# Two depthwise convolutions on TensorE: from 4 lags of 32 channels to 8 lags of 16 channels with two output phases

## The chip, the cores and the metric

The kernel runs on all 8 cores of one Trainium2 chip, two of the 16 sequences on each core. The metric is the device time in microseconds of the slowest core.

## What is computed

A hybrid layer on x of shape 16 x 1024 x 256 in float32: a delta-rule attention block, a slot feed-forward block, a softmax attention, and the feed-forward block again. The change lies in the first block, and there in the two depthwise causal convolutions of v:

```python
v = silu(dw_causal_conv(h @ Wv, conv_v_w))          # 4 taps
local_out = dw_causal_conv(v, local_w)              # 7 taps per channel
mid_out   = dw_causal_conv(v, mid_w)                # 25 taps per channel
outs = [local_out, mid_out, delta_out, v]           # delta_out: delta rule over chunks of 32
feats = mean, var of each and the 6 pairwise products, per head of 64 channels
logits = MLP([h, feats]); out = sum(softmax(logits) * outs)  # then norm and Wo
```

The delta rule needs, for every chunk of 32 tokens, the inverse of a unit triangular matrix.

## The kernel before, in words

A core works through its two sequences one after the other. `sequence` (line 2487) calls a stage for each part, and a stage is a block: all five engines run their own instruction lists, order each other by semaphores, and meet at its end. The two stages that matter are `project_and_convolve` (line 536) and `delta_rule` (line 912). `setup` (line 114) runs once ahead of them; its GpSimd builds `k.stack` (line 205), the stationary matrices of the convolutions.

**The convolutions.** v is kept channel-major, 128 channels by 1024 tokens in two halves a. A depthwise convolution becomes a matmul whose 128 contraction rows are 4 lags (`SHIFTS`) of 32 channels (`CG`): the tile `rep` holds, for each group of 32 channels, four copies of v, each shifted by one token. Sixteen DMAs per half (line 599), issued by SP, make these copies straight from v in SBUF, each from 32 partitions to 32 partitions. A stationary tile of 128 x 32 (a diagonal of taps per lag) then gives 32 output channels; four groups go to the four column groups of the array, so that the output is channel-major, 128 channels by 512 tokens in a bank. The 25 taps take `MID_STEPS` = 7 steps and the 7 taps `LOCAL_STEPS` = 2 (`convolve_unit`, line 690, matmul at 697). ACT copies each bank out (`keep_unit` 792, `keep_local` 798); PE transposes the results to token-major (`turn_path`, line 702, at 709); ACT copies these into `mid_tm` and `local_tm` (`keep_path`, 804).

**What runs beside it.** DVE does the 4-tap convolutions of k, v and q (line 865), builds the chunk matrices A (885), and solves the triangular systems by substitution (lines 514 and 516, 62 instructions) on blocks that have gone through DRAM: SP writes A's blocks to `bounce` (607) and loads them as `block_a` (613). X, the inverse, goes out again (617) and comes back into `Xd` (624). ACT writes its transpose XT (848), in its own order behind the four copies of the mid path; SP writes that out (619), then issues 624, and the stage ends. In `delta_rule` SP loads it into `TT` (997), and PE needs both `Xd` and `TT`.

**The order on ACT at the front of the stage** is written out by hand: the squares of k (777), `silu(1, 0)` of v (773), `keep_rows(0)` (781), `silu(1, 1)`, two evacuations of q (763), the tanh of beta (824). DVE needs that tanh for `negd` and so for A; PE's second half of q, its transposes to token-major and then the convolutions come behind A.

**The scan.** `delta_rule` runs 10 steps in which six parts of neighbouring 128-token tiles overlap. At the end of a step ACT squares the local path of the next tile (`square_others`, 1197) and the delta output of the last one (1203), then begins the next step with the copies `AT5` (1213, 1214), `AT6` (1217), z (1224, 1225) and u (1228). PE makes u from r at 1067 and the state update from u at 1095. GpSimd multiplies the pairs of paths; DVE sums features per head (`feature_sums`, 956). Squares and sums of mid and v are made over all tiles at once, ahead of the scan (lines 833, 902, 1135, 1137, 1219).

Of the kernel before, what the change touches and what calls it, by code (L numbers as in the profile page):

```python
# [23 lines left out]
P = 128  # L24
# [9 lines left out]
SHIFTS, CG = 4, 32  # L34
GROUPS = D // CG
MID_STEPS = -(-MID // SHIFTS)
PAD = SHIFTS * (MID_STEPS - 1)
LOCAL_STEPS = -(-LOCAL // SHIFTS)
STACK_STEPS = MID_STEPS + LOCAL_STEPS
PATHS = 4  # L40
# [73 lines left out]
def setup(nc, w, k, ps, s, ff, io, x_first, ones_rows):  # L114

    with ExitStack() as tmp:
# [3 lines left out]
        taps = sb("su_taps", [P, STACK_STEPS * GROUPS])  # L120
        eye32 = sb("su_eye32", [P, CG])
# [24 lines left out]
        with nc.Block() as block:  # L146
            @block.sync
            def _(sp):
# [8 lines left out]
                for u in range(T // 2):  # L157
# [5 lines left out]
                     (taps, w["taps"]), (eye32, w["eye32"]),  # L163
# [8 lines left out]
                    (k.incl, w["incl"])]  # L172
# [15 lines left out]
                             ones[:].unsqueeze(1).to_broadcast([QROWS - NCOMB * AD, NBUF * GH, L])).then_inc(s.kept, 16)  # L188
                load(io.loaded, *late)
                sp.wait_ge(s.kept, 16)  # L190
# [3 lines left out]
            def _(pool):  # L194
# [10 lines left out]
                nc.gpsimd.tensor_tensor(k.stack[:], bc(taps[:], CG),  # L205
                                        eye32[:].unsqueeze(1).to_broadcast([P, STACK_STEPS * GROUPS, CG]),
# [286 lines left out]
def early_features(m):  # L493

    return m.prob[:].rearrange("p n c -> p (n c)").rearrange("p (t f h) -> p t f h", t=T, h=H)


def substitution_tensors(m, TT):

    def two_squares(flat):  # L500
        both = flat.rearrange("p (s i j) -> p s i j", i=CHUNK, j=CHUNK)
        return both[:, 0], both[:, 1]

    return (*two_squares(TT.rearrange("p t n -> p (t n)")[:, 0:2 * CHUNK * CHUNK]),
            *two_squares(m.local_tm.rearrange("p t d -> p (t d)")))


def substitute(nc, dve, settle, tensors, columns):

    block_a, product, X, _ = tensors  # L510
# [11 lines left out]
def project_and_convolve(nc, k, m, rep, pre, A, TT, bounce, ps, s, lc, io, stored, stored_before, dr):  # L522
# [7 lines left out]
    BEHIND = 2 * (3 + L) + 2  # L530
    sq = [channel_major(m.local_tm), accs[2]]
    local_cm = pre[:].rearrange("p i a l -> p (i a l)")[:, BEHIND:BEHIND + HALVES * L].rearrange("p (a l) -> p a l", a=HALVES)
# [11 lines left out]
    tensors = substitution_tensors(m, TT)  # L544
    block_a, product, X, _ = tensors
    XT = block_a
    LOCAL_BANKS = (2, 3, 4, 5)
    scratch = T // 2
# [10 lines left out]
    def out_cm(a, col, n):  # L559

        r, c = 4 * a + col // D, col % D
        return k.xn[:, r:r + n // D, 0:D] if n >= D else k.xn[:, r, c:c + n]

    units = [(a, n) for a in range(HALVES) for n in range(NB)]
# [4 lines left out]
    with nc.Block() as block:  # L569
        @block.gpsimd  # L570
        def _(pool):

            nc.gpsimd.memset(rep[:, :, 0:PAD + SHIFTS - 1], 0.0).then_inc(s.padded, 1)

            pool.wait_ge(s.rows_ps, 1)
            nc.gpsimd.memset(X, 0.0).then_inc(s.unit, 1)
            pool.wait_ge(s.unit, 1)
            nc.gpsimd.memset(X.rearrange("p i j -> p (i j)")[:, 0:CHUNK * CHUNK:CHUNK + 1], 1.0).then_inc(s.unit, 1)
# [5 lines left out]
            pool.wait_ge(s.rep0, 16 * SHIFTS * (P // CG))  # L584
            pool.wait_ge(s.rep1, 16 * SHIFTS * (P // CG))
            nc.gpsimd.memset(Xd[:], 0.0).then_inc(lc.zeroed, 1)
            pool.wait_ge(lc.inverse, 1)
            nc.gpsimd.memset(TT[:, scratch // 2:scratch], 0.0).then_inc(lc.zeroed, 1)
            pool.wait_ge(lc.turned, T)
            nc.gpsimd.memset(TT[:, scratch:], 0.0).then_inc(lc.zeroed, 1)  # L590

        @block.sync
        def _(sp):

            def copies(a, shifts):
                sp.wait_ge(s.silu, HALVES + a + 1)
                for sh in shifts:
                    for g in range(P // CG):
                        sp.dma_start(rep[CG * sh:CG * (sh + 1), a * (P // CG) + g, PAD + sh:PAD + L],
                                     vT[CG * g:CG * (g + 1), a, 0:L - sh]).then_inc((s.rep0, s.rep1)[a], 16)  # L600

            sp.wait_ge(s.padded, 1)
            copies(0, range(SHIFTS))
# [26 lines left out]
        def _(pe):  # L630
# [59 lines left out]
            def convolve_unit(u, bank, first, end):  # L690

                a, n = units[u]
                for j in range(first, end):
                    lag = SHIFTS * (j - first)
                    for g in range(P // CG):
                        gg = a * (P // CG) + g
                        last = nc.tensor.matmul(  # L697
                            ps[CG * g:CG * (g + 1), bank, :], k.stack[:, j * GROUPS + gg, :],
                            rep[:, gg, PAD + n * BANK - lag:PAD + (n + 1) * BANK - lag],
                            start=(j == first), stop=(j == end - 1))  # L700
# [1937 lines left out]
```

## Time and profile before

| | |
|---|---|
| median of 3 runs | 922.01 us (921.21 to 922.29) |
| the profiled execution, its own time | 923.75 us |
| its span, slowest core (0) | 922.0 us, granted clock 0.967 |
| spans of the 8 cores | 908.1 to 922.0 us |
| PE / DVE / ACT / POOL busy | 851.6 / 591.7 / 456.2 / 241.7 us |
| convolution matmuls (line 697), both sequences | 576 records, 63.0 us |

One matmul of float32 operands shows as two records; a float32 transpose shows as one. The two sequences show the same pattern in the changed stages, the second about 444 us behind the first, so one of them is shown. In the timelines a row merges instructions of one line; the bracket at its end is the idle time before it and what ended that.

### The profile page before, as it was taken

To read this page: it belongs to the slowest core of one execution; us is meant where nothing else is said; L and a number is where in the kernel's file an instruction comes from. 1 tells how busy PE (TensorE), PEld (TensorE's weight loads), DVE (VectorE), ACT (ScalarE), POOL (GpSimd) and SP (SyncE) were. 2 spreads that over 40 slices of the span, in tenths; PEclk is the share of its full clock that TensorE was granted. 3 is DMA by queue.
4 is the path that set the end of the run, shared out by engine and by line. 5 is a ranking of instruction groups with operands and counts; after the bars stand their busy time and mean duration, and the time that the engine had idled before them with its cause. 6 is when DMAs were issued, how large, how long until landed. Compare 5 with 4: busy or idle time off the path is not lost. (4 is left out here: it accounts for less than half of the span.)

```text
span 922.0 us, 21941 instructions; the slowest of 8 cores (908.1 to 922.0 us)
## 1 busy us (share of the span) xinstructions
PE 851.6 (92%) x9135; PEld 486.7 (53%) x9135; DVE 591.7 (64%) x1203; ACT 456.2 (49%) x971; POOL 241.7 (26%) x412
## 2 busy tenths in 40 slices
PE   6899899898899999999998989999989999999987
PEld 3453488637564444535655346873656554544455
DVE  2988557627575888853559855771655578887335
ACT  4472545243425477675436454532542436677641
POOL 2220545205134122232002025540330322332110
PEclk9899899999989999999989988999998999999999
DMA  8473400000102255000015521000000135320001
GB/s 189 140 166 64 86 2 2 1 1 1 46 0 76 69 71 73 5 2 2 1 47 110 119 71 17 2 1 1 0 1 1 36 98 81 48 28 3 2 1 47
DMA packets 52034, 39.47 MB, mean 43 GB/s; under 512 B 31493, under 2 KB 44741, under 8 KB 51929
## 3 DMA queue, kind: packets, MB, share of 16 engines
q1 hardware_dynamic: 51935, 38.07, 18.9%
q8 instruction: 72, 1.18, 0.6%
q14 instruction: 27, 0.22, 0.1%
HBM read 11.58 MB, written 5.32 MB: 18 GB/s over the span
## 5 line engine op out<-in xcount | busy, mean ns | idle before, releaser
L2095 DVE TENSOR_REDUCE sa_nm<-ps 128x2 f32<-128x1024 f32 (+4 forms) x160 | 172.8, 1113 | 30.2 <-PE ps L2053 29.6
L2171 ACT ACTIVATE pre<-ps 128x512 f32<-128x512 f32 (+3 forms) x384 | 159.4, 492 | 56.9 <-PE ps L2053 54.8
L2053 PE MATMUL ps<-sa_qs,sa_ks 99*32 99x512 bf16 (+3 forms) x1536 | 105.5, 329 | 5.7 <-ACT pre L2171 3.4
L2053 PE MATMUL ps<-sa_ks,sa_qs 96*32 96x512 bf16 (+3 forms) x1536 | 100.9, 327 | 4.8 <-DVE sa_nm L2095 3.5
L2179 POOL TENSOR_SCALAR_AFFINE_SELECT pre<-pre 128x256 f32<-128x256 f32 x128 | 52.2, 409 | 176.1 <-ACT pre L2171 174.0
L2192 PE MATMUL ps<-pre,sa_va 128*17 128x512 f32 (+3 forms) x768 | 78.8, 486 | 1.3 <-POOL pre L2179 0.9
L2053 PEld LDWEIGHTS ps<-sa_qs,sa_ks 99*32 99x32 bf16 x1536 | 39.9, 95 | 70.0 <-ACT pre L2171 46.6
L386 PE MATMUL ps<-identb 128*128 128x512 bf16 x257 | 65.7, 398 | 0.0
L697 PE MATMUL ps<-rep,stack 128*32 128x512 f32 x576 | 63.0, 593 | 0.0
L2053 PEld LDWEIGHTS ps<-sa_ks,sa_qs 96*32 96x32 bf16 x1536 | 40.5, 96 | 35.3 <-DVE sa_nm L2095 16.9
L2053 PE MATMUL ps<-causal,identb 128*32 128x128 bf16 x1024 | 52.2, 220 | 0.0
L963 POOL TENSOR_TENSOR A<-paths 128x256 f32<-128x256 f32 x44 | 31.3, 739 | 65.6 <-DVE paths L1180 65.6
L697 PEld LDWEIGHTS ps<-rep,stack 128*32 128x32 f32 x576 | 18.3, 110 | 41.6 <-issue 41.5
L386 PEld LDWEIGHTS ps<-identb 128*128 128x128 bf16 x257 | 25.7, 105 | 25.4 <-issue 4.5
L981 POOL TENSOR_TENSOR dr_squares<-paths 128x256 f32<-128x256 f32 x48 | 33.6, 732 | 0.0
L2053 PEld LDWEIGHTS ps<-causal,identb 128*32 128x32 bf16 x1024 | 29.5, 97 | 5.0
L340 POOL TENSOR_TENSOR rstd<-vare,mhalf 128x2 f32<-128x2 f32 x24 | 16.8, 698 | 55.4 <-DVE vare L332 55.4
L865 DVE SCALAR_TENSOR_TENSOR paths<-pre,cw,paths 128x1024 f32<-128x1024 f32 x24 | 30.5, 1283 | 0.6
L2283 PE MATMUL ps<-xnT,wqkvT 128*128 128x512 f32 x64 | 28.5, 598 | 2.3 <-PEq L1661 2.3
L514 DVE TENSOR_TENSOR pre<-paths,pre 128x31 f32<-128x31 f32 (+15 forms) x62 | 21.3, 344 | 7.8 <-DMA pre<-bounce 5.8
L1174 DVE COPY dr_s<-ps 64x128 f32<-64x128 f32 x28 | 8.1, 289 | 27.3 <-PE ps L1095 26.9
L2192 PEld LDWEIGHTS ps<-pre,sa_va 128*17 128x17 f32 x768 | 18.1, 97 | 14.1 <-DVE sa_o L2201 3.0
(372 smaller groups left out, 1689.5 us busy)
## 6 DMA issues: line engine op xcount, KB each, us to landing
sa_qs<-sa_parts SPq DMA_DIRECT2D x48, 64.0 KB, 2.6
sa_ks<-sa_parts SPq DMA_DIRECT2D x48, 64.0 KB, 2.6
sa_qs<-sa_parts SPq DMA_DIRECT2D x24, 128.0 KB, 5.4
sa_ks<-sa_parts SPq DMA_DIRECT2D x24, 128.0 KB, 5.9
rep<-paths SPq DMA_DIRECT2D x16, 128.0 KB, 2.4
out_y<-x SPq DMA_DIRECT2D x8, 256.0 KB, 2.3
rep<-paths SPq DMA_DIRECT2D x16, 127.9 KB, 3.2
rep<-paths SPq DMA_DIRECT2D x16, 127.8 KB, 3.2
```

What stands on the lines that cost most here:

```text
L386: nc.tensor.matmul(scratch, k.identb[:, 0:P], k.identb[:], start=True, stop=True)
L514: settle(nc.vector.tensor_tensor(product[:, rows, solved], X[:, j:j + 1, solved].to_broadcast(shape), block_a[:, rows, j:j + 1].to_broadca ...
L697: last = nc.tensor.matmul(ps[CG * g:CG * (g + 1), bank, :], k.stack[:, j * GROUPS + gg, :], rep[:, gg, PAD + n * BANK - lag:PAD + (n + 1) ...
L865: ins = nc.vector.scalar_tensor_tensor(acc[:, a, :], src[:, j:j + L], k.cw[:, tap, a, j:j + 1], acc[:, a, :], ALU.mult, ALU.add)
L963: eng.tensor_tensor(with_delta[:, t % 2, 1 + n, :], m.delta_tm[:, t, :], paths[n][:, t, :], ALU.mult).then_inc(s.d_products, 1)
L981: nc.gpsimd.tensor_tensor(squares[:, t0 % 2, 1 + n, :], paths[i][:, t0, :], paths[j][:, t0, :], ALU.mult).then_inc(s.products, 1)
L2053: last = nc.tensor.matmul(out[CG * q:CG * (q + 1)], weights[:, CG * q:CG * (q + 1)], moving, start=start, stop=stop, skip_group_check=True)
L2095: nc.vector.tensor_reduce(nm[:, g % 2, op.c, op.t, op.j:op.j + op.heads], cols, AX.X, ALU.max, negate=True).then_inc(s.slot_free, 1)
L2171: nc.scalar.activation(pt[:, gs % 2, j, off:BANK], ring_bank(ring_use(gs, j))[:, off:], ACT.Exp, scale=RATIO).then_inc(s.ring_out, 1)
L2179: nc.gpsimd.affine_select(block, block, [[0, 2], [1, P]], ALU.is_ge, 0.0, base=0, channel_multiplier=-1).then_inc(s.masked, 1)
L2192: last = nc.tensor.matmul(ps[2 * AD * j:2 * AD * j + AD + 1, SUM_BANK, off:BANK], va[:, kt, g * GH + j, :], pt[:, gs % 2, j, off:BANK], st ...
L2283: last = nc.tensor.matmul(ps[:, u, :], k.wqkvT[:, c, i * D + a * P:i * D + (a + 1) * P], k.xnT[:, c, n * BANK:(n + 1) * BANK], start=(c == ...
```

## The change

A contraction row is now one of 8 lags of 16 channels, and an output column is one of 2 output phases (even and odd tokens) of 16 channels. The moving operand covers 512 tokens of one phase, which is the whole sequence. `MID_STEPS` becomes 4 and `LOCAL_STEPS` 1, over 16 groups.

- `rep` is filled in two hops: ACT writes v a second time, split by phase (`silu_in_phases`, two instructions), SP writes that to a DRAM tensor `phased`, and one DMA per group of 16 channels reads it back with an outer dimension of 32 rows (16 channels x 2 phases), 4 shifts and 512 tokens: 256 KB to all 128 partitions.
- A bank now holds 64 channels with both phases as 128 rows. ACT's `spread` copies each bank out twice with a per-partition mask of 0 and 1 into every second token column; `turn_path` is a real matmul with that as stationary operand and a selection matrix `sel` of 64 columns as moving operand, which adds the two phases and turns to token-major.
- The order on PE becomes convolve 0 and 1, sums of squares, turn 0, pick, convolve 2, turn 1, convolve 3, turn 2, turn 3. XT is behind all of `keep_path` on ACT.
- The tensors of the substitution move to other memory, so that `block_a` waits for two of DVE's convolutions instead of three and the last local copies no longer wait for X.
- New waits: SP holds the reads of `phased` until its write has landed; ACT waits for both writes ahead of `spread(0)`, and for the second pick ahead of `keep_path(0)` (which overwrites the rows the pick reads); PE waits for `keep_path(0)` ahead of convolve 3. GpSimd zeroes `Xd` after the transposes of v instead of after all copies, and the rest of `pre` after PE's last turn.
- Squares and sums of mid and v move into the scan: `square_others` covers three paths (128 x 768), the sums cover two paths and six products. The three wide reduces and two wide squares over all tiles go; the sum of v stays.

```diff
-SHIFTS, CG = 4, 32
+SHIFTS, PHASES = 8, 2
...
-            def copies(a, shifts):
-                sp.wait_ge(s.silu, HALVES + a + 1)
-                for sh in shifts:
-                    for g in range(P // CG):
-                        sp.dma_start(rep[CG * sh:CG * (sh + 1), a * (P // CG) + g, PAD + sh:PAD + L],
-                                     vT[CG * g:CG * (g + 1), a, 0:L - sh]).then_inc((s.rep0, s.rep1)[a], 16)
+            def write_phased(a):
+                sp.wait_ge(lc.split, a + 1)
+                sp.dma_start(phased[a, :, :, LATE:].rearrange("c r (q d) -> c r q d", d=D),
+                             in_phases[a].rearrange("p (r q) d -> p r q d", r=PHASES)).then_inc((lc.phased0, lc.phased1)[a], 16)
+            def copies(a):
+                sp.wait_ge((lc.phased0, lc.phased1)[a], 16)
+                row = LATE + LP
+                for g in range(P // CHANS):
+                    sp.dma_start(rep[:, a * (P // CHANS) + g, PAD:],
+                                 bass.AP(phased.tensor, (a * P + g * CHANS) * PHASES * row,
+                                         [[row, PHASES * CHANS], [1, SHIFTS // PHASES], [1, LP]]))\
+                        .then_inc((s.rep0, s.rep1)[a], 16)
...
-            copies(1, range(1))
             sp.wait_ge(s.blocks_out, 16 * BLOCKS)
-            sp.wait_ge(s.conv, 3 * HALVES)
+            sp.wait_ge(s.conv, 2 * HALVES)
             sp.dma_start(block_a, bounce[0].rearrange("b g r c -> (b g) r c")).then_inc(lc.blocks, 16)
-            copies(1, range(1, SHIFTS))
+            copies(1)
...
+            def convolve(b):
+                for c, (first, end) in enumerate(((0, MID_STEPS), (MID_STEPS, STACK_STEPS))):
+                    for j in range(first, end):
+                        lag = SHIFTS // PHASES * (j - first)
+                        for i in range(BANK_GROUPS):
+                            g = BANK_GROUPS * b + i
+                            weights = k.stack[:, (j * GROUPS + g) * PHASES:(j * GROUPS + g + 1) * PHASES, :]
+                            last = nc.tensor.matmul(
+                                ps[CG * i:CG * (i + 1), CONV_BANKS[b][c], :], weights.rearrange("p r n -> p (r n)"),
+                                rep[:, g, PAD - lag:PAD + LP - lag], start=(j == first), stop=(j == end - 1))
+            def turn_path(b):
+                for c in range(2):
+                    pe.wait_ge(lc.kept, 2 * b + c + 1)
+                    for t in range(T):
+                        last = nc.tensor.matmul(ps[:, TURNED_BANKS[b][c], t * CH:(t + 1) * CH],
+                                                spread_of(c, b)[:, t * P // D, col:col + P], k.sel[:, 0:CH], ...
...
+                    for r in range(PHASES):
+                        last = nc.scalar.activation(spread_of(c, b)[:, :, r::PHASES],
+                                                    ps[:, CONV_BANKS[b][c], :].rearrange("p (r d) -> p r d", d=D // PHASES),
+                                                    ACT.Copy, scale=k.sel[:, CH + r:CH + r + 1])
...
+            silu_in_phases(0)
             silu(1, 0)
...
             keep_rows(0)
+            silu_in_phases(1)
             silu(1, 1)
             evacuate(2, 0)
...
-                    nc.scalar.activation(squares[:, t % 2, 0, :], m.local_tm[:, t, :], ACT.Square).then_inc(s.square, 1)
+                    nc.scalar.activation(squares[:, t % 2, 0:3, :], m.paths[:, 0:3, t, :], ACT.Square).then_inc(s.square, 1)
...
-                        feature_sums(5, squares[:, t0 % 2], t0, 4).then_inc(s.summed, 1)
+                        feature_sums(3, squares[:, t0 % 2], t0, 6).then_inc(s.summed, 1)
```

In `setup`, `stack` grows from 72 x 32 to 160 x 16 columns, `sel` is loaded, and SP writes the zero columns of `phased` with two small DMAs.

## Rows read from the trace of the kernel before

**Rows 1.** Timeline of PE, convolution stage of the first sequence: start, length, line, operation, tiles, count

```profile
64.29 12.22 PE L697 MATMUL ps<-rep,stack 128*32 128x512 f32 x112
...
77.19 9.62 PE L697 MATMUL ps<-rep,stack 128*32 128x512 f32 x88
86.74 1.06 PE L660 MATMUL ps<-pick,paths 128*128 128x8 f32 x8
...
97.31 1.97 PE L709 MATMUL ps<-ident,xn 128*128 128x128 f32 x16
99.11 1.91 PE L709 MATMUL ps<-ident,pre 128*128 128x128 f32 x16
```

**Rows 2.** Timeline of ACT, same stage

```profile
47.46 1.04 ACT L773 ACTIVATE paths<-paths 128x1024 f32<-128x1024 f32 x1
49.14 0.60 ACT L781 ACTIVATE x<-ps 128x512 f32<-128x512 f32 x1 [0.64 <-PE ps L652]
50.12 1.06 ACT L773 ACTIVATE paths<-paths 128x1024 f32<-128x1024 f32 x1 [0.39 <-DVE paths L865]
51.08 1.07 ACT L763 ACTIVATE pre<-ps 128x512 f32<-128x512 f32 x2
52.04 0.20 ACT L824 ACTIVATE beta<-ps 128x32 f32<-128x32 f32 x1
...
99.93 2.01 ACT L848 ACTIVATE pre<-paths 128x1024 f32<-128x1024 f32 x1
```

**Rows 3.** Timeline of DVE, same stage

```profile
52.34 0.18 DVE L880 TENSOR_SCALAR beta<-beta 128x32 f32<-128x32 f32 x1 [0.57 <-ACT beta L824]
...
93.80 0.19 DVE L516 TENSOR_TENSOR paths<-paths,pre 128x31 f32<-128x31 f32 x1
```

**Rows 4.** Timeline of SP's DMA queue, same stage

```profile
48.58 10.19 SPq L599 DMA_DIRECT2D rep<-paths  x16
58.81 2.87 SPq L607 DMA_DIRECT2D bounce<-A  x4
...
65.80 0.50 SPq L613 DMA_DIRECT2D pre<-bounce  x1
...
101.96 0.33 SPq L619 DMA_DIRECT2D bounce<-pre  x1
```

**Rows 5.** DMA issues by tiles, whole span: count, KB each, us to landing

```profile
bounce<-paths SPq DMA_DIRECT2D x2, 512.0 KB, 2.6
```

**Rows 6.** Busy time by stretch, 32 to 35 us: engines, PE clock, DMA share, GB/s

```profile
32.00:35.00 3.00, 1.05 (x5) 0.46 (x4) 2.37 (x5) 0.39 (x1) 0.29 (x1) 1.00 1.02 395
```

**Rows 7.** Timeline of PE, end of the span

```profile
901.75 3.79 PE L1696 MATMUL ps<-ffb_alpha,xn 128*128 128x64 f32 x32 [1.10 <-DVE ffb_alpha L1826]
```

**Rows 8.** Timeline of the delta rule's scan, second sequence, one step: ACT

```profile
587.94 0.40 ACT L1197 ACTIVATE dr_squares<-paths 128x256 f32<-128x256 f32 x1
588.25 0.41 ACT L1203 ACTIVATE A<-paths 128x256 f32<-128x256 f32 x1
588.78 0.27 ACT L1213 ACTIVATE dr_at<-ps 32x128 f32<-32x128 f32 x1
...
590.36 0.39 ACT L1228 ACTIVATE dr_u<-ps 128x256 f32<-128x256 f32 x1
```

**Rows 9.** Timeline of PE, the same step

```profile
588.10 0.65 PE L1042 MATMUL ps<-ident,A 128*128 128x128 f32 x4
...
589.04 1.10 PE L1067 MATMUL ps<-dr_r,pre 128*128 128x64 f32 x8
...
590.79 0.71 PE L1095 MATMUL ps<-dr_u,k_tm 128*128 128x128 f32 x4
```

**Rows 10.** Timeline of DVE, the same step

```profile
587.05 0.86 DVE L1155 SCALAR_TENSOR_TENSOR dr_r<-ps,negd,x 128x64 f32<-128x64 f32 x4 [0.34 <-PE ps L1022]
```

**Rows 11.** Timeline of POOL, setup

```profile
25.04 4.07 POOL L205 TENSOR_TENSOR stack<-su_taps,su_eye 128x2304 f32<-128x2304 f32 x1
```

**Rows 12.** Timeline of DVE, setup

```profile
25.11 4.46 DVE L246 TENSOR_SCALAR wo<-su_wo,su_onorm,su_mixw 128x256 f32<-128x256 f32 x2
```

More of the change, by code:

```diff
@@ L493, in early_features, with substitution_tensors, square @@
 def early_features(m):
[L495 to L505, printed above, removed]
+    return m.prob[:].rearrange("p n c -> p (n c)")[:, 0:T * H].rearrange("p (t h) -> p t h", h=H)
+SQUARE = CHUNK * CHUNK
+BLOCK_A = 2 * (3 + L) + 2
+PRODUCT = BLOCK_A + SQUARE
+def substitution_tensors(k):
+    def square(flat, first):
+        return flat[:, first:first + SQUARE].rearrange("p (i j) -> p i j", j=CHUNK)
+    flat = k.pre[:].rearrange("p i a l -> p (i a l)")
+    return square(flat, BLOCK_A), square(flat, PRODUCT), square(k.x1[:].rearrange("p t d -> p (t d)"), SQUARE)
 def substitute(nc, dve, settle, tensors, columns):
-    block_a, product, X, _ = tensors
+    block_a, product, X = tensors
     for j in columns:
@@ L688, in gram @@
                 last.then_inc(s.gram, 1)
[L690 to L700, printed above, removed]
-                return last
@@ L703, in turn_path @@
-            def turn_path(c, some):
-                for v in some:
-                    pe.wait_ge(*((lc.tm, v + 1) if c else (s.tm, T)))
-                    for j in range(2):
-                        for aa in range(HALVES):
-                            tile = slice((2 * v + j) * P, (2 * v + j + 1) * P)
-                            last = nc.tensor.transpose(ps[:, v, j * D + aa * P:j * D + (aa + 1) * P],
-                                                       local_cm[:, aa, tile] if c else out_cm(aa, tile.start, P), k.ident[:])
+            def convolve(b):
[8 more added lines that the diff above has]
+                                rep[:, g, PAD - lag:PAD + LP - lag], start=(j == first), stop=(j == end - 1))
+                    last.then_inc(lc.conv, 1)
@@ L830, in _ @@
             silu(2, 0)
-            act.wait_ge(s.tm, T)
-            nc.scalar.activation(m.ev[:], m.v_tm, ACT.Square).then_inc(lc.square, 1)
             silu(2, 1)
@@ L1057, in _ @@
                             for above, below in ((B0, B1), (B2, B3)):
-                                last = nc.tensor.matmul(y5[below, h], AT5[above, t1 % 2, h, below], Xd[above, t1 * H + h, 0:C],
+                                last = nc.tensor.matmul(y5[below, h], AT5[above, t1 % 2, h, :], Xd[above, t1 * H + h, 0:C],
                                                         start=(h == 0), stop=True, skip_group_check=True)
@@ L1205, in _ @@
                 square_others(0)
-                for i in range(2):
-                    nc.scalar.activation(m.feats[:, :, (3 * i + 1) * H:(3 * i + 2) * H], early_features(m)[:, :, i, :], ACT.Copy)
+                nc.scalar.activation(m.feats[:, :, 2 * H:3 * H], early_features(m), ACT.Copy)
                 for t0, t1, t2, t3, t4, t in steps:
@@ L2484, with sequence @@
 }
-def sequence(nc, k, ps, s, stacked, bounce, ones_rows, stored, stored_before, store, load):
+def sequence(nc, k, ps, s, stacked, bounce, phased, ones_rows, stored, stored_before, store, load):
     with ExitStack() as first:
@@ L2579, in lags @@
     def lags(w, taps, steps):
-        padded = np.zeros((D, SHIFTS * steps), w.dtype)
-        padded[:, :taps] = w[:, ::-1]
-        return padded.reshape(GROUPS, CG, steps, SHIFTS).transpose(3, 1, 2, 0).reshape(P, steps * GROUPS)
+        padded = np.zeros((PHASES, D, SHIFTS * steps), w.dtype)
+        for r in range(PHASES):
+            padded[r, :, PHASES - 1 - r:PHASES - 1 - r + taps] = w[:, ::-1]
+        by_row = padded.reshape(PHASES, GROUPS, CHANS, steps, SHIFTS)[..., ::-1].reshape(PHASES, GROUPS, CHANS, steps, -1, PHASES)
+        return by_row.transpose(2, 5, 4, 3, 1, 0).reshape(P, steps * GROUPS * PHASES)
     def rows(v, n):
```

221 lines of the change are left out of this document (112 added, 109 removed).

## The prediction

> **What bounds the kernel now.** The page of the profile names PE, busy for most of the span. But that share is an average, and the change touches one stage and the scan behind it, so I read these two in timelines, engine by engine. In the convolution stage [rows 1] PE runs 112 + 88 + 88 = 288 records of the convolutions almost without a gap from 64.29; then come 16 transposes of mid and 16 of local. The second group of 88 starts at 77.19 and the next work at 86.74: 9.55 / 88 = 0.108 us a record. Transposes go at (99.11 - 97.31) / 16 = 0.1125 us. What ends the stage, however, is not PE's last transpose. ACT's transposed copy XT runs at 99.93 [rows 2], 35.64 us after the first convolution; SP sends it out at 101.96 [rows 4], and everything the scan needs comes behind that. XT had its operand long before: the substitution on DVE ended at 93.99 [rows 3]. It waited in ACT's own order for the copies of the mid path, and these for the first 16 transposes. So the path is: tanh of beta, A, q, transposes, convolutions, first transposes, XT. At its front DVE waits 0.57 us for the tanh [rows 3]. This is what to see: a saving on PE counts only as far as it brings XT forward, and a delay on ACT ahead of the tanh counts in full.
>
> In the scan ACT is on the path of a step: u is copied at 590.36, directly behind five copies that began at 588.78 [rows 8], although PE's product for it had ended at 590.14 and PE's next product starts as soon as u is there, at 590.79 [rows 9].
>
> **Setup.** GpSimd's product for the stack takes 4.07 us for 2304 columns [rows 11], and DVE's two short scalings stand still beside it for 4.46 us [rows 12]. With 2560 columns it takes 4.07 x 2560 / 2304 = 4.52: **+0.45 us**, once, as DVE's list sets the end of setup. SP's two extra small DMAs cost nothing: their issues lie beside that list.
>
> **Front of the stage.** ACT gets two more Silus of 128 x 1024 per sequence. One costs 1.06 us alone and about 0.96 in a row (50.12 to 51.08 [rows 2]): 1.92 us. ACT idles there twice, 0.64 us ahead of `keep_rows(0)` and 0.39 ahead of `silu(1, 1)` [rows 2]. The first new Silu takes up both gaps, and pushes `keep_rows(0)` by 0.3; the second then starts at 50.12, where its input comes ready. What is left is one Silu, **+0.96 us** on the tanh, on DVE's A and on PE's start, now 65.25. Their read takes every second element, which no row shows. XT, with its stride of 32 elements, takes 2.01 us for the same 1024 [rows 2], so a Silu lies between 1.06 and 2.01; below nothing is excluded, since instructions are added. I take the lower end, because a step of two is nearer to a contiguous read than to one of 32; the upper end adds 1.9 us per sequence.
> The Trainium skill speaks to this (Advanced Engine Details and Errata, SBUF Cachelines): a read needs two hits on a 16-byte line to run at full speed. By that rule a step of two float32 is free and XT's step is not; the trace agrees on the second half.
>
> **Copies.** Before, 16 DMAs of 128 KB take 10.19 us of issue [rows 4], 2 MB at 206 GB/s. Now the write of 512 KB starts at 48.6 and lands in about 2.6 [rows 5], near 51.5 (shorter runs may cost some more; I take 51.9). Eight reads of 256 KB follow, behind the second write. The rate of such reads stands in no row; bounds are 206 GB/s and the 395 GB/s of DRAM loads [rows 6]. 2.6 MB from 51.4 end at 58 to 64.2, and with some 1.7 us of latency land at 60 to 66. PE needs them at 65.25: hidden, but for 0.7 us at the slow end. I take a rate nearer the loads, as these are DRAM loads too.
> The Trainium skill (SBUF — State Buffer, Door 1) says that 32 partitions reach 8 of the 16 ports and 218 GB/s, and 128 partitions all of them. By that rule the old copies were at their limit, which the 206 bears out, and the new ones are not: they would land by 62.
> On SP's queue the four writes of A stand behind these reads. A is ready at 58.6, so they keep their place, and the load of `block_a` loses the four copies that stood ahead of it (65.80 [rows 4]); it starts near 64.5. The substitution gains about a microsecond, which is worth nothing: it has 6 us in hand before XT. The reads of the second half come next and land by 74 to 79; PE wants them at 79.4.
>
> **PE.** Convolutions: 16 groups x 5 steps x 2 = 160 records x 0.108 = 17.3 us, before 31.1. Turns: 8 x 8 matmuls x 2 records = 128, each with a fresh stationary 128 x 128 and 64 columns. The row of just that shape gives 3.79 / 32 = 0.118 [rows 7], the transposes 0.1125 [rows 1]; 128 x 0.115 = 14.7 us, before 3.6. The sums of squares and the pick (0.99 us [rows 1]) stay, 1.85 together, and two more changes between matmul shapes cost some 0.2. PE's list ends 34.05 us after its start (33.7 to 34.5), before 36.6. But XT was behind the first 16 transposes only, at 35.64; now it is behind the last turn and its copy (0.6), at 34.7. So of 2.6 us saved only **-0.94** reaches XT. PE does not stall on the way: `spread` of a bank is four copies of about 0.5 to 0.6 us [rows 2], 2.4 us, while PE has the next convolution (4.3) or turn (3.7) to do; the last `spread` ends near 93, the last turn starts at 95.5. Of the new waits, ACT's for the pick (done at 79.4) holds `keep_path(0)` and `spread(2)`, whose bank is not ready before 82.9; PE's for `keep_path(0)` is met at 80.6, seven microseconds early. GpSimd's later zeroing runs beside XT.
>
> Both sequences together: front +0.96, PE -0.94, so XT stays where it was, **+0.0**, within 0.4 either way.
>
> **The scan.** The wide squares and reduces before it stood beside DMA waits; taking them away gives nothing. Inside, ACT squares 768 columns, not 256: (1.06 - 0.40) / 768 = 0.86 ns a column [rows 2, 8], 512 x 0.86 = 0.44 us more. ACT was free at 588.66, PE's transposes end at 588.75 [rows 9], and the copy starts at 588.78. A queued instruction starts some 0.1 us before its forerunner's end (588.25 against 588.34), so ACT has 0.1 to 0.2 us of slack, and 0.21 of the 0.44 moves u (an estimate). It does so in the four steps in which both squares stand there; a fifth has only the one, with 0.4 us to spare. **+0.84 per sequence.** The bounds are 0 and 4 x 0.44 = 1.8. DVE's sums grow by 0.27 and 0.55 us a step; r waits 0.34 for PE [rows 10], so r comes 0.2 later, at 588.1, and PE takes it at 589.04 [rows 9]: hidden.
>
> **Sum.** 0.45 + 2 x (0.96 - 0.94 + 0.84) = +2.2 us. The profiled execution took 923.75, its span 922.0; the difference lies around the span and is not touched. The terms are differences, so I add them to the median, 922.01 (the profiled run stands 1.7 above it): **924.2 us**. About 0.2%, 1.8 us, is what a measurement of this kernel can tell from no change, so 920.2 and 923.9 are the borders.
>
> **Rivals.**
> 1. *The scan does not feel the longer square* (the side opposite to mine). Place: between the square and the copy `AT5`. For it: ACT waits for PE's transposes there today, by 0.1 us. Against: the slack is less than half of what is added. If ACT's idle 1.5 us before the square could be used, the term is 0: 922.5, no change. It decides at 0.44 us of slack a step.
> 2. *Turns are cheaper* than any row shows, because a stationary load hides behind the matmul before it. Sixty-four columns stream in an eighth of a convolution record's 0.43 us on its column group, 0.054 us. Half way there, 0.085 a record, PE saves 3.8 us per sequence, XT follows until the substitution's end: 924.2 - 7.7 = 916.5; a fifth off, 918.3. Against: 0.1125 and 0.118 in two shapes with 128 stationary columns.
> 3. *The copies come late*, the slower side. At 206 GB/s or less the first half costs PE 0.7 us and the second, queued behind A's blocks, about 3 us (82.9 for 79.4): +3.5 per sequence, 931. It decides at about 220 GB/s.
> 4. *The strided Silus cost double*: +1.9 per sequence, 928.
>
> **How the numbers follow.** My case 0.42, its own range 922.4 to 926; rival 1 0.22; rival 2 0.16; rival 3 0.13; rival 4 0.07. Slower than 923.9: two thirds of my case (0.28) and rivals 3 and 4: 0.48. Faster than 920.2: rival 2 and a little of rival 1 (0.04): 0.20. The rest, 0.32, is no change. Range 918 to 929: it leaves out about half of rival 2 and half of rival 3, with rival 4 inside.
>
> **What would show it.** Right: 320 convolution records near 0.108 and 256 turn records near 0.115; no idle time on PE between its first convolution and its last turn; XT 34.7 us after the first convolution; four scan steps longer by 0.2 us, with `AT5` directly behind the squares; the stack's product at 4.5. Wrong: PE idle until a landing of `rep`, a Silu of 2 us, turn records well under 0.11, scan steps as long as before.

## The result and the profile after

The changed kernel took **939.06 us** (median of 8 runs), the kernel before 923.15 in the same series (10 runs): 1.0171 of it, with a 95% interval of 1.0146 to 1.0196. Intervals here and below leave out runs in which one die ran at a lower clock than the other, single times stand where too few comparable runs are left for one, and a *mean over dies* is the mean span of the cores of those dies (cores 0 to 3, 4 to 7) on which no core's granted clock was below 0.96. The profiled execution took 936.94, its span 934.9 on core 2; the other cores end between 917.0 and 927.8.

SP's queue on core 2, first sequence, answers to [rows 4]:

```profile
49.88 3.16 SPq L610 DMA_DIRECT2D phased<-xn  x2
60.81 6.88 SPq L617 DMA_DIRECT2D rep<-phased  x8
67.74 5.81 SPq L629 DMA_DIRECT2D bounce<-A  x4
76.30 0.34 SPq L633 DMA_DIRECT2D pre<-bounce  x1
76.69 6.03 SPq L617 DMA_DIRECT2D rep<-phased  x8
```

The DMA issues of the same core from 45 to 135 us (count, KB each, median us to landing) answer to [rows 5]:

```profile
rep<-phased SPq DMA_DIRECT2D x16, 256.0 KB, 5.7
phased<-xn SPq DMA_DIRECT2D x2, 512.0 KB, 12.2
bounce<-A SPq DMA_DIRECT2D x4, 128.0 KB, 5.5
pre<-bounce SPq DMA_DIRECT2D x1, 512.0 KB, 4.6
bounce<-x SPq DMA_DIRECT2D x1, 512.0 KB, 2.6
```

Read the two together: two writes of 512 KB leave SP within 3.2 us, and the next thing on the queue starts at 60.81, as it reads what they wrote. The write of `phased` takes 12.2 us to land; a write of the same 512 KB (`bounce<-x`, which is X, the inverse) takes 2.6 in the same stretch. A's four blocks, the load of `block_a` (`pre<-bounce`) and the second half's copies stand behind it.

What this does to PE, on the same core:

```profile
65.75 0.81 PE L396 MATMUL ps<-identb 128*128 128x512 bf16 x3
73.57 10.97 PE L718 MATMUL ps<-rep,stack 128*32 128x512 f32 x80 [7.01 <-DMA rep<-phased]
84.35 1.04 PE L672 MATMUL ps<-paths,ones 128*32 128x512 f32 x8
```

And the stretches around it (columns: length, busy time of PE, PEld, DVE, ACT, POOL with counts, granted clock, DMA share, GB/s):

```profile
62.00:66.00 4.00, 3.25 (x27) 2.71 (x27) 3.93 (x4) 4.00 (x8) 0.24 (x1) 1.00 0.87 105
66.00:72.00 6.00, 0.56 (x3) 0.07 (x1) 1.50 (x2) 4.72 (x6) 1.57 (x1) 0.93 0.94 296
72.00:78.00 6.00, 4.43 (x24) 1.31 (x28) 0.00 (x0) 0.00 (x0) 0.00 (x0) 0.50 0.60 87
78.00:84.00 6.00, 6.00 (x64) 1.84 (x59) 2.64 (x11) 3.65 (x5) 0.00 (x0) 1.00 0.89 283
```

PE stands idle for 7.01 us until a landing of `rep`; on the eight cores it is 0.2 to 7.0 us in the first sequence, and 0.8 to 5.1 on five of them in the second. Its granted clock then is 0.50 from 72 to 78 us (the 1.2 GHz level), and the first 80 records take 10.78 us (84.35 - 73.57) where 80 others take 8.60 below. So the idle time costs twice.

Core 4 in the second sequence shows the same stage where the copies came in time. PE, answering to [rows 1]:

```profile
505.92 8.79 PE L718 MATMUL ps<-rep,stack 128*32 128x512 f32 x80
514.52 1.04 PE L672 MATMUL ps<-paths,ones 128*32 128x512 f32 x8
515.50 2.00 PE L728 MATMUL ps<-sel,xn 128*128 128x64 f32 x16
517.33 1.95 PE L728 MATMUL ps<-sel,pre 128*128 128x64 f32 x16
```

and ACT's XT [rows 2]:

```profile
540.65 1.96 ACT L872 ACTIVATE pre<-x 128x1024 f32<-128x1024 f32 x1
```

(514.52 - 505.92) / 80 = 0.1075 us a convolution record, (517.33 - 515.50) / 16 = 0.114 a turn record, and XT starts 540.65 - 505.92 = 34.73 us after the first convolution.

Front of the stage, ACT on core 2 [rows 2]:

```profile
48.71 1.14 ACT L793 ACTIVATE xn<-paths 128x1024 f32<-128x1024 f32 x1
49.75 1.04 ACT L789 ACTIVATE paths<-paths 128x1024 f32<-128x1024 f32 x1
50.78 0.60 ACT L803 ACTIVATE x<-ps 128x512 f32<-128x512 f32 x1
51.31 1.12 ACT L793 ACTIVATE xn<-paths 128x1024 f32<-128x1024 f32 x1
52.34 1.04 ACT L789 ACTIVATE paths<-paths 128x1024 f32<-128x1024 f32 x1
53.29 1.06 ACT L779 ACTIVATE pre<-ps 128x512 f32<-128x512 f32 x2
54.24 0.20 ACT L848 ACTIVATE beta<-ps 128x32 f32<-128x32 f32 x1
```

The two Silus in phases (L793) take 1.14 and 1.12 us, and ACT's two gaps of [rows 2] are gone. The delay on ACT reaches PE as well. Core 4, first sequence:

```profile
53.11 1.16 PE L706 MATMUL ps<-kT 64*128 64x128 f32 x16 [0.94 <-ACT pre L779]
55.03 1.86 PE L706 MATMUL ps<-kT 64*128 64x128 f32 x16 [0.76 <-DVE A L905]
56.82 4.62 PE L657 MATMUL ps<-xnT,wq 128*128 128x512 f32 x8
```

The same three groups in the kernel before, core 0, second sequence:

```profile
496.33 1.16 PE L686 MATMUL ps<-kT 64*128 64x128 f32 x16 [0.35 <-ACT pre L763]
498.26 1.16 PE L686 MATMUL ps<-kT 64*128 64x128 f32 x16 [0.76 <-DVE A L885]
499.45 3.70 PE L637 MATMUL ps<-xnT,wq 128*128 128x512 f32 x8
```

The gap behind ACT's copy of q has grown from 0.35 to 0.94 us. It is 0.9 or more on 13 of the 16 pairs of core and sequence, and on 3 of these the clock falls behind it: here the granted clock is 0.55 from 55 to 58 us, and the two groups that follow take 6.48 us for 4.86. In the kernel before, this happens on no pair.

Setup, POOL [rows 11]:

```profile
25.45 4.54 POOL L215 TENSOR_TENSOR stack<-su_taps,su_eye 128x2560 f32<-128x2560 f32 x1
```

The scan, second sequence, ACT of one step [rows 8]:

```profile
599.01 0.83 ACT L1208 ACTIVATE dr_squares<-paths 128x768 f32<-128x768 f32 x1
599.75 0.41 ACT L1214 ACTIVATE A<-paths 128x256 f32<-128x256 f32 x1
600.05 0.25 ACT L1223 ACTIVATE dr_at<-ps 32x128 f32<-32x128 f32 x1
...
601.61 0.38 ACT L1236 ACTIVATE dr_u<-ps 128x256 f32<-128x256 f32 x1
```

PE of this step and the one before [rows 9]:

```profile
592.72 1.10 PE L1082 MATMUL ps<-dr_r,pre 128*128 128x64 f32 x8
...
600.12 1.10 PE L1082 MATMUL ps<-dr_r,pre 128*128 128x64 f32 x8
```

The step is 7.40 us long. The distances between the same products on every core are 7.22 before and 7.40 after in four steps of each sequence, and equal in the others: +0.72 a sequence.

### The profile page after: what moved, and what is told of

Same layout as the page of the kernel before. It is cut to its first block and busy times, and to the rows that moved or that the text cites. A ratio compares the mean times of both kernels' runs of the same rounds, so it can differ in the third digit from the quotient of the medians.

```text
span 934.9 us, 21775 instructions; the slowest of 8 cores (917.0 to 934.9 us)
## 1 busy us (share of the span) xinstructions
PE 842.7 (90%) x9050; PEld 498.6 (53%) x9071; DVE 590.6 (63%) x1197; ACT 471.8 (50%) x985; POOL 244.6 (26%) x412
## 3 DMA queue, kind: packets, MB, share of 16 engines
HBM read 20.04 MB, written 7.42 MB: 29 GB/s over the span
## 5 line engine op out<-in xcount | busy, mean ns | idle before, releaser
L396 PE MATMUL ps<-identb 128*128 128x512 bf16 x236 | 58.3, 383 | 2.0 <-issue 1.2
L2061 PEld LDWEIGHTS ps<-sa_ks,sa_qs 96*32 96x32 bf16 x1536 | 40.7, 96 | 36.3 <-DVE sa_nm L2103 17.0
L718 PE MATMUL ps<-rep,stack 128*32 128x512 f32 x320 | 40.2, 658 | 12.1 <-DMA rep<-phased 12.1
L528 DVE TENSOR_TENSOR pre<-x,pre 128x31 f32<-128x31 f32 (+15 forms) x62 | 21.3, 343 | 28.0 <-DMA pre<-bounce 26.0
L996 POOL TENSOR_TENSOR dr_squares<-paths 128x256 f32<-128x256 f32 x48 | 36.1, 782 | 0.0
L718 PEld LDWEIGHTS ps<-rep,stack 128*32 128x32 f32 x320 | 11.0, 120 | 37.1 <-issue 36.9
L971 DVE TENSOR_REDUCE xn<-dr_squares 128x24 f32<-128x1536 f32 x16 | 27.9, 1745 | 2.6 <-POOL dr_squares L996 2.5
L817 ACT ACTIVATE xn<-ps,sel 128x512 f32<-128x512 f32 x16 | 11.6, 788 | 29.5 <-PE ps L718 29.5
## 6 DMA issues: line engine op xcount, KB each, us to landing
phased<-xn SPq DMA_DIRECT2D x4, 512.0 KB, 11.3
```

Source lines behind the costliest of these rows:

```text
L396: nc.tensor.matmul(scratch, k.identb[:, 0:P], k.identb[:], start=True, stop=True)
L718: last = nc.tensor.matmul(ps[CG * i:CG * (i + 1), CONV_BANKS[b][c], :], weights.rearrange("p r n -> p (r n)"), rep[:, g, PAD - lag:PAD + L ...
L971: return nc.vector.tensor_reduce(m.feats[:, t, first * H:(first + n) * H].rearrange("p (n h) -> p n h", h=H), src.rearrange("p n (h d) -> ...
L996: nc.gpsimd.tensor_tensor(squares[:, t0 % 2, 3 + n, :], paths[i][:, t0, :], paths[j][:, t0, :], ALU.mult).then_inc(s.products, 1)
L2061: last = nc.tensor.matmul(out[CG * q:CG * (q + 1)], weights[:, CG * q:CG * (q + 1)], moving, start=start, stop=stop, skip_group_check=True)
```

## The experiments

Two distances tell most of it, read from each core's timelines: **front**, from the first projection to the first convolution, and **rest**, from there to the end of XT. Medians of 8 cores and the largest, in us, and the landing of the write of `phased` (page of the profiled core, whole span):

```
kernel               front seq 1    rest seq 1     front seq 2    rest seq 2     write lands
before               29.64 / 30.49  37.65 / 37.65  29.64 / 29.65  37.65 / 37.66  -
changed              35.56 / 38.02  38.20 / 38.73  32.69 / 35.83  36.82 / 39.16  11.3
e1_align             31.62 / 32.19  39.75 / 41.88  30.65 / 30.66  38.46 / 40.83  3.8
e1b_contig           31.89 / 33.15  37.91 / 39.79  31.36 / 32.20  36.56 / 39.56  6.6
e1c_align_contig     31.29 / 32.19  36.56 / 41.22  30.66 / 30.68  36.57 / 36.72  3.5
e7_pitch2112         31.19 / 32.17  38.44 / 41.69  30.66 / 32.18  36.56 / 40.09  3.3
e8_pitch2080         30.70 / 32.16  40.50 / 41.65  30.65 / 31.17  36.58 / 40.15  3.5
e10_order            31.14 / 32.19  38.14 / 41.10  30.66 / 32.17  36.57 / 36.58  3.3
e13_half             31.29 / 32.18  36.56 / 38.24  30.66 / 32.17  36.56 / 36.58  3.5
e14_half_unaligned   38.64 / 39.25  38.61 / 39.29  34.95 / 36.96  38.27 / 39.28  10.3
```

**Where the write's time goes.** e1_align gives the rows of `phased` a pitch of 576 floats in place of 515, with their data from column LEAD = 64 in place of 3:

```diff
-                sp.dma_start(phased[a, :, :, LATE:].rearrange("c r (q d) -> c r q d", d=D),
+                sp.dma_start(phased[a, :, :, LEAD:].rearrange("c r (q d) -> c r q d", d=D),
...
-                row = LATE + LP
+                row = LEAD + LP
```

> Edit: the rows of phased in DRAM get a pitch of 576 floats (2304 bytes) in place of 515 (2060), their data start at column 64 and the three zeros stand in columns 61 to 63. The copies still start at a column that moves by one float from lag to lag. In the changed kernel the write of 512 KB landed 12.2 us (median of the profiled core) after its issue, where the write of A's blocks of the same size (bounce<-x) landed in 2.6. Theory A (the write is slow because each of its rows starts and ends inside a line of DRAM): the write lands in 3 to 5 us, the first copies are issued by 53.5, PE has no idle time ahead of its first convolution, and the time falls from 939 to 923 to 927 (1.000 to 1.005 of the kernel before). Theory B (the runs of 1 KB in SBUF, 1024 of them a write, make it slow): the write still takes 9 us or more and the time stays at 935 to 940 (1.014 to 1.020). Theory C (any write to DRAM and read back by eight cores at this moment is slow): as B, and the next two kernels stay there too.

The write lands in 3.8 us in place of 11.3. One comparable run: 927.5 us. Theory A holds for the write. What A did not foresee is the rest: up to 41.9 us where 36.6 were due.

e1b_contig leaves the pitch; `xn` has rows of 257 floats, `qT` contiguous ones:

```diff
-    in_phases = [k.xn[:, a * (L // D):(a + 1) * (L // D), 0:D] for a in range(HALVES)]
+    in_phases = [m.qT[:, a, :].rearrange("p (r l) -> p r l", r=PHASES) for a in range(HALVES)]
```

> Edit: the Silu puts its phases into qT, whose rows are contiguous, so that the write of phased has 256 runs of 2 KB in place of 1024 of 1 KB. The rows in DRAM keep the pitch of 515 floats. ACT's wait for the two writes moves ahead of silu(2, 0), which overwrites qT. Theory A (unaligned rows in DRAM): no change, the write lands in 9 us or more, 935 to 940 us (1.014 to 1.020 of the kernel before). Theory B (many short runs): the write lands in 3 to 6 us and the time falls to 923 to 928 (1.000 to 1.006). Theory C (any such write): no change.

(The true count is 512 runs of 1 KB a write, not 1024.) The write lands in 6.6 us, between the two theories' numbers; 933.6 and 947.3 us. e1c_align_contig makes both edits:

> Both edits of the two kernels before: aligned rows in DRAM and contiguous runs of 2 KB in qT. Theories A and B each forecast 923 to 927 us (1.000 to 1.005 of the kernel before), with the write landing in 3 to 4 us. Theory C (the way over DRAM itself is slow while eight cores use it): 932 or more, the write still 7 us or more. If the write lands fast but the copies take longer than 6 us each, the reads at columns that are no multiple of 64 are what is left.

3.5 us; one comparable run, 930.7. Taken from 3.5, the unaligned write of 512 runs costs 7.8 us more and that of 256 runs 3.1, under half. So the cost grows with the number of runs that start and end off an aligned address. Short runs cost little by themselves (3.8 against 3.5).

How much alignment it takes:

> As e1c_align_contig, but the rows in DRAM have a pitch of 528 floats (2112 bytes, a multiple of 64 and of no higher power of two) and start at column 16. It asks how much alignment the write needs, and times the change with its copies mended once more. If 64 bytes are enough: the write lands in 3.3 to 4.0 us and the time is that of the prediction, 922 to 927 us (0.999 to 1.006 of the kernel before: setup +0.45, stage -0.1, scan +0.72 a sequence). If a row has to start on 256 bytes: 5 to 10 us and 1.008 or more.

> As e7_pitch2112, but with rows of 520 floats (2080 bytes) that start at column 8: aligned to 32 bytes and, every second one, not to 64. The write landed in 3.2 us at 2112 and in 7.5 us at 2060 with the same runs. If 32 bytes are the unit of a write in DRAM: 3.2 to 4.0 us. If 64: 5 to 7.5 us.

3.3 us at 2112 bytes and 3.5 at 2080: a multiple of 32 bytes is enough here; whether 8 or 16 would be, no run shows. The Trainium skill (Collectives: The Full Stack, Rules for kernel authors) asks for collectives' buffers to be aligned to 32 bytes, lest the hardware read, modify and write; these landings agree with the number. That it reads is not shown: the profiles' pages count 20.04 MB read from HBM with rows of 2060, 2112 and 2304 bytes alike.

e7_pitch2112 is also the change with its write mended, in time: 1.0093 of the kernel before [1.0052, 1.0134]. Half of the loss is left. Its core 3 shows where; SP's queue, first sequence:

```profile
51.77 3.12 SPq L611 DMA_DIRECT2D phased<-qT  x2
55.01 6.04 SPq L618 DMA_DIRECT2D rep<-phased  x8
61.79 5.80 SPq L630 DMA_DIRECT2D bounce<-A  x4
71.13 0.34 SPq L634 DMA_DIRECT2D pre<-bounce  x1
71.52 7.32 SPq L618 DMA_DIRECT2D rep<-phased  x8
```

and PE:

```profile
81.60 1.01 PE L681 MATMUL ps<-pick,paths 128*128 128x8 f32 x8
85.15 7.01 PE L719 MATMUL ps<-rep,stack 128*32 128x512 f32 x40 [2.54 <-DMA rep<-phased]
```

The second half's copies leave at 71.5, when A's blocks have landed, and PE waits for them until 85.15, again with slow records behind the gap: 7.01 us for 40, where 40 take 4.50 on core 1, which does not wait. The two losses, 2.5 and 2.5 us, make up the core's rest (41.7 for 36.6). They also read at columns one float apart. e9_noshift lets all four start at the same aligned column:

> As e1c_align_contig, but all four copies of a row start at the same aligned column (the lags within a row are left out of the computation). It prices the copies' unaligned reads. In the base eight copies of 256 KB landed 5.5 us after their issue. If unaligned starts cost the reads, they land in under 4.5 us; if not, in 5.2 to 5.8.

They land in 6.2 us: unaligned reads cost nothing that shows. e10_order moves four of the copies:

```diff
+            copies(1, range(4))
             sp.wait_ge(s.blocks_out, 16 * BLOCKS)
...
-            copies(1)
+            copies(1, range(4, 8))
```

> Base: aligned rows and contiguous runs (e1c_align_contig, and e7_pitch2112, which measured 1.0093 of the kernel before). There the write of phased lands in 3.2 to 3.5 us and PE no longer waits ahead of its first convolution, but on half of the cores of the first sequence the second half's copies come late: PE idles 2 to 3 us ahead of convolve(2), and from the first convolution to the end of XT it takes 39 to 42 us in place of 36.6. SP issues them only when A's blocks have landed (71.5 on one core), though their source had been in DRAM since 55. Edit: four of these eight copies are issued ahead of SP's wait for A's blocks, four behind it. Theory A (the queue's order makes the second half late): the distance returns to 36.6 on 14 or more of the 16 (core, sequence) pairs, and the time falls to 0.999 to 1.005 of the kernel before, which is where the prediction's other terms put it (+0.45 once, -0.1 and +0.72 a sequence). Theory B (the rate of eight cores that read at once makes them late): the distance stays above 38 on 4 or more pairs, and the time at 1.006 to 1.012.

The rest stays above 38 on 4 of the 16 pairs (cores 0 to 3, first sequence), which is theory B's number, and the five comparable runs have a median of 932.5 us (the one of the kernel before: 927.9). On these four cores PE now waits 0.6 to 1.6 us for the copies, and the 40 records behind the gap take 1.3 to 2.9 us longer; the two together make up the excess of the rest. The substitution comes next in line. Core 1, PE, then the first and the last instruction of the substitution on DVE, then XT:

```profile
82.18 7.36 PE L720 MATMUL ps<-rep,stack 128*32 128x512 f32 x40 [1.61 <-DMA rep<-phased]
79.59 0.21 DVE L529 TENSOR_TENSOR pre<-x,pre 128x31 f32<-128x31 f32 x1 [12.19 <-DMA pre<-bounce]
102.88 0.19 DVE L531 TENSOR_TENSOR x<-x,pre 128x31 f32<-128x31 f32 x1
105.50 1.95 ACT L873 ACTIVATE pre<-x 128x1024 f32<-128x1024 f32 x1
```

The load of `block_a` now lands in 8.4 us (profiled core, first sequence), behind the four copies, where it took 4.6 in the changed kernel. The substitution ends 0.9 to 2.4 us ahead of XT on these cores, but later than XT is due (34.6 us after the first convolution), and on core 4 XT does wait for it, 0.34 us. So this order trades one late thing for another. To see whether the second half is all that remains, e13_half takes its copies away, and e14_half_unaligned does so with the old pitch:

```diff
-            copies(1)
...
-                                rep[:, g, PAD - lag:PAD + LP - lag], start=(j == first), stop=(j == end - 1))
+                                rep[:, g % (P // CHANS), PAD - lag:PAD + LP - lag], start=(j == first), stop=(j == end - 1))
```

> Base: aligned rows and contiguous runs (e1c_align_contig, e7_pitch2112: 1.0093 of the kernel before). Edit: the second half's copies are left out, and convolve(2) and convolve(3) read the first half's rows again; the output of channels 128 to 255 is left out of the computation with that, PE's work is the same. If the late second half is all that remains: from the first convolution to the end of XT 36.6 us on 15 or 16 of the 16 pairs of core and sequence, and the prediction's other terms (+0.45 once, -0.1 and +0.72 a sequence) give 0.999 to 1.005 of the kernel before. If something else was missed in the prediction (TensorE's clock, the front of the stage under load), the stage is short again but the time stays at 1.006 or more.

> Base: the changed kernel (rows of 2060 bytes). Edit: the second half's copies left out as in e13_half. It prices the late write alone: the first convolution still starts 32 to 38 us after the first projection on most cores of the first sequence (30.65 where the copies are in time), and the time is above e13_half by what the slowest core loses there, 4 to 9 us a run (1.005 to 1.013 of the kernel before). If the second half was the larger part, it comes within 2 us of e13_half.

e13_half: the rest is 36.6 on 15 of 16 pairs; 925.4 and 934.8 us beside 922.4 and 921.9 of the kernel before, too few for an interval. Its mean over dies is 918.3 against 916.2 (8 and 10 dies), 2.0 more, with a standard error of 0.9. e14_half_unaligned: 936.2 to 941.6 (four runs, median 938.4), as long as the changed kernel, though in its trace the front is 3.1 and 2.3 us longer. So the late write alone can make the loss. In the changed kernel the second half hides behind it: PE waits for it on 2 of 16 pairs, 0.15 and 0.23 us. Once the write is mended, the second half costs some 4 to 6 us, and not exactly known: e7_pitch2112's mean over dies stands 5.7 above the kernel before (921.5 against 915.8, 15 and 34 dies), where e13_half's stands 2.0 above; its six comparable runs have a median of 931.7, against 925.4 for e13_half's better run.

**The clock.**

```diff
-            keep_warm(nc, k, ps[:, 4, :], 4)
+            keep_warm(nc, k, ps[:, 4, :], 24)
```

> Edit: 24 in place of 4 matmuls that keep TensorE busy ahead of the first convolution, about 5 to 9 us of them; the copies are left as they are. It prices the loss of clock: in the changed kernel the first 80 records of the convolution took 10.8 us on the profiled core where 8.6 were due, at a granted clock of 0.50 in part of them. If the clock falls because PE is idle, these records return to about 8.6 and the time falls by 2 to 5 us for two sequences (934 to 937, 1.012 to 1.016 of the kernel before). If the late copies alone cost the time, it stays at 938 to 940, and on the cores whose copies come early the added matmuls stand in the way, at 3 to 5 us a sequence.

The rest falls from 38.20 to 36.57 in the first sequence and from 36.82 to 36.56 in the second (medians): 1.6 and 0.3 us of the loss are clock. The front stays at 35.42, and in the second sequence its median is 34.98, where cores whose copies were in time had 30.65: the added matmuls stand in the way. 1.0115 [1.0043, 1.0187].

**Can it win?** On top of e1c_align_contig:

```diff
             spread(3)
+            act.wait_ge(lc.inverse, 1)
+            nc.scalar.activation(XT, X.rearrange("p i j -> p j i"), ACT.Copy).then_inc(lc.inverse, 1)
             keep_path(2)
```

> Base: aligned rows and contiguous runs (e1c_align_contig), where on most cores the convolution stage took 67.2 us from its first projection to the end of XT, as long as before (67.3). Edit: ACT's XT stands right behind spread(3) in place of last, and GpSimd zeroes the product's part ahead of the part that waits for the last turn. In the base the substitution ended near 534.4 and XT ran at 540.9, behind keep_path(3); the next block opened at 546.1, behind SP's loads that need XT's and the inverse's write. Theory A (ACT's order holds the end of the stage, as the prediction said of XT): XT runs 5 to 6.5 us earlier, the next block opens 3 to 4.5 us earlier, and two sequences save 6 to 9 us against the base: 0.990 to 0.997 of the kernel before. Theory B (the stage is bound by PE's turns, and the time behind it by the matmuls that keep TensorE warm, whose clock falls in the longer or shorter gap): XT comes earlier, but the first Y of the scan does not by more than 1 us a sequence: 0.999 to 1.006.

0.9986 [0.9941, 1.0031]; XT does come earlier, the rest is 34.8 and 34.1 us (medians of the two sequences). Then the second Silu moves behind the tanh, and SP writes the second half behind the first half's copies:

```diff
-            silu_in_phases(1)
             silu(1, 1)
...
             first_tap(2, 0)
+            silu_in_phases(1)
```

> Edit on top of e5_xt_early: the second Silu in phases moves from ahead of the tanh to behind first_tap(2, 0), where ACT stood idle for 4.0 us, and SP writes the second half behind the first half's copies. The prediction put +0.96 us a sequence on this Silu (from the first projection to the first convolution 30.65 us, before 29.64). If that is its place, this distance returns to 29.6 to 29.8 and the time falls by 1.5 to 2 us against e5_xt_early. If the front is set by something else (GpSimd's or DVE's part of A), it stays at 30.6 and the time stays.

The front is 29.64 (median of both sequences): that Silu was its whole growth, and the low clock at the front is seen on none of the 16 pairs. 1.0025 [0.9989, 1.0061]: neither is told apart from the kernel before, though e5_xt_early's interval lies below that of e7_pitch2112. Much of the gain is lost where the second half comes late again: PE waits for it on 11 of 16 pairs of e5_xt_early (1.0 to 2.9 us) and on 10 of e6_xt_phase (0.5 to 3.6). On the six other pairs of e6_xt_phase the next block opens 36.3 to 37.2 us after the first convolution, on these ten 36.9 to 41.8; in e1c_align_contig the median is 40.0. A small part is given back behind the stage. PE of e6_xt_phase, core 3, first sequence, one of the six; its first convolution starts at 63.26:

```profile
99.76 1.08 PE L1057 MATMUL ps<-ident,A 128*128 128x128 f32 x4 [2.22 <-PEq L584]
...
103.94 5.58 PE L397 MATMUL ps<-identb 128*128 128x512 bf16 x20
109.45 0.21 PE L1097 MATMUL ps<-dr_z,pre 32*32 32x32 f32 x1
```

The next block opens 36.5 us after that convolution (39.9 on core 0 of e1c_align_contig in the same sequence), but its 20 matmuls that keep TensorE warm take 5.58 us (5.09 there), so the first products with the loaded inverse (L1097; the expectations call them the first Y) come 2.9 us earlier, not 3.4. Two more versions joined all edits, the last with 10 in place of 16 of these matmuls:

> All edits together: aligned rows, contiguous runs, the copies' order of e10_order, XT ahead of keep_path(2), the second Silu in phases behind the tanh. From the traces of e6_xt_phase: from the first projection to the first convolution 29.65 us (1.0 less), the block behind the stage opens some 3 to 4 us earlier than in e1c_align_contig, of which 16 to 20 matmuls that keep TensorE warm ahead of the scan's first Y give back 1 to 2. If the late copies were what e6_xt_phase (1.0025) still lost: 0.990 to 0.997 of the kernel before. If the gain is given back behind the stage: 0.998 to 1.004.

> As e11_all, with 10 in place of 16 of the matmuls that keep TensorE warm ahead of the scan's first Y. In e6_xt_phase they ended at 109.45, about 3 us behind the landing of the last load that the first Y needs. If they set the scan's start now: 1 to 3 us a sequence less than e11_all (0.985 to 0.995 of the kernel before). If the clock falls for want of them: no gain or a loss against e11_all.

One comparable run each, 923.5 and 939.4 us: no verdict by times. Their means over dies, 916.8 and 916.4 (7 dies each) beside 916.6 of the kernel before (10), show neither a gain nor a loss beyond some 2 us, nor one from the fewer warm matmuls. Their rest is 35.3 to 37.3 (medians), longer than e6_xt_phase's 33.3 and 33.8: with the order of e10_order the substitution is late, and XT waits for it on 14 and 13 of the 16 pairs. No version is shown to beat the kernel before.

## Why the prediction was wrong

- **Copies**: this step failed. It let the write of `phased` land in "about 2.6" us, "near 51.5", on the strength of a row that agreed in bytes [rows 5], and called the copies hidden. It measured 11.3 to 12.2, and the kernels with other pitches and runs show why: rows of 2060 bytes that start at byte 12 of each, in 512 runs. "Shorter runs may cost some more" named half of it: halving the runs costs 0.3 us where rows are aligned, and 4.7 where they are not. The prediction's range for the step came from read rates alone; the write had no upper bound, though no row showed an unaligned one.
- Its second half missed too: the second half's copies were to land by 74 to 79. With the write mended (e7_pitch2112), PE waited for them until 81 to 85 on seven of eight cores of the first sequence. They stand behind the load of `block_a`, which was to start near 64.5, 0.7 us ahead of the first convolution; on core 3 it starts 2.7 behind it, as A's four blocks take 5.8 us on the queue, not the 2.9 of [rows 4], and have to land first. Moving four copies ahead (e10_order) did not end the wait. Rival 3 had named this place and about 3 us; its test, "about 220 GB/s", was beside the point, as the first lateness came from a landing and not from a rate. The rate itself was there: 338 GB/s from 75 to 80 us on core 7 of e1c_align_contig, while the second half's copies ran, above the old copies' 206. That agrees with the Trainium skill (SBUF — State Buffer, Door 1), by which 32 partitions reach half of the 16 ports and 128 partitions all.
- The loss of clock behind PE's idle time (1.6 us in the first sequence, 0.3 in the second, e4_warm) was in no term.
- **Setup**: forecast 4.52, measured 4.54; that the stage begins 0.45 later is not seen, as its first projection starts at 35.2 before and 35.3 after (medians of cores that differ by up to 4 us). **Front**: forecast +0.96, measured +1.01 (29.64 to 30.65) where TensorE kept its clock, and 1.5 more, 32.17, where it did not (core 3 of e13_half); no term had this. The Silu with a step of two costs what a contiguous one does, 1.1, so rival 4 falls. **PE**: records of 0.1075 and 0.114 for 0.108 and 0.115, XT at 34.73 for 34.7; rival 2 falls. **Scan**: +0.18 in four steps, +0.72 for +0.84; rival 1 falls.
- **Sum**: with both kinds of late copies out of the way (e13_half) the mean over dies stands 2.0 us above the kernel before, with a standard error of 0.9, where the prediction had +2.2. The other terms hold together to within that; each by itself is shown only in its own rows.

Left open: why the second half, with the write mended, is late in the first sequence more often than in the second. On e7_pitch2112 the eight cores start the stage within 3.7 us of each other there and within 7.1 in the second, which would fit a shared path to DRAM; no run varied that.

## What to carry to other kernels

A hop over DRAM is priced by its landing, and that by the address and length of each run as well as by bytes: compare the destination's pitch before a row of the trace is borrowed. Give rows in DRAM a pitch and a start that are multiples of 32 bytes or more, since the padding cost nothing that showed. When a copy gets a dependency that it did not have, redo the timetable of all that stands behind it on its queue, and add the clock that TensorE loses while it waits; here even gaps of 0.94 us on PE came with such a loss, on 3 of 13 pairs.

## What the runs showed of the hardware that was not expected

- A write of 512 KB into DRAM took 11.3 us in 512 runs of 1 KB at rows of 2060 bytes whose data start at byte 12, 6.6 in 256 runs of 2 KB, and 3.3 to 3.8 at rows of 2080, 2112 and 2304 bytes.
- Reads that start at any float did not suffer: copies of 256 KB landed in 6.2 us from one aligned column (e9_noshift) and in 5.0 and 6.1 from shifted ones (e1c_align_contig, e7_pitch2112).
- After 7.01 us of idle time PE ran at a granted clock of 0.50 from 72 to 78 us, and 80 records took 10.78 us for 8.60. On core 4, behind a gap of 0.94 us, it was 0.55 from 55 to 58 us, and eight records of q took 4.62 us for 3.70.
